# Three parts instead of six for the tile loads of a cross-interaction tower

## What was changed

The 20 tiles are loaded in three parts (0-6, 7-13, 14-19), each a group that VectorE writes to PSUM with a group that it writes to SBUF. A load waits until layer 2 has made both groups of its part, and the products of layer 1 in either group wait for the whole part. ScalarE issues its loads of the first part where it issued those of tiles 3-6, those of the second where it issued those of tiles 10-13, and those of the third where it issued those of tiles 14-17. Bytes, products and matmuls stay.

```diff
-PARTS = (SG[0], PG, SG[1], UG[0], SG[2], UG[1])
+PARTS = ((SG[0][0], PG[1]), (SG[1][0], UG[0][1]), (UG[1][0], SG[2][1]))
...
-    def part_made(n, part):
-
-        return {0: (s_ps, g_s(n, 0)), 1: (s_pu, g_pu(n, 0)), 2: (s_ps, g_s(n, 1)), 3: (s_pu, g_pu(n, 1)),
-                4: (s_ps, g_s(n, 2)), 5: (s_pu, g_pu(n, 2))}[part]
+    def wait_made(eng, n, part):
+
+        eng.wait_ge(s_ps, g_s(n, part))
+        eng.wait_ge(s_pu, g_pu(n, part))
+
+    def part_of(group):
+        return next(k for k, (a, b) in enumerate(PARTS) if a <= group[0] < b)
...
                     if i >= 2:
-                        sp.wait_ge(*part_made(AT[2, i - 2], part))
+                        wait_made(sp, AT[2, i - 2], part)
...
-                    act.wait_ge(*part_made(n, part))
+                    wait_made(act, n, part)
...
                 s_highs(n, 0)
-                load_outer(n, 0)
                 if n and ORDER[n - 1][0] == 2:
-                    load_outer(n - 1, 5)
+                    load_outer(n - 1, 2)
                 p_highs(n, 0)
                 p_highs(n, 1)
-                load_outer(n, 1)
+                load_outer(n, 0)
                 s_highs(n, 1)
-                load_outer(n, 2)
...
                 s_highs(n, 2)
-                load_outer(n, 3)
-                load_outer(n, 4)
+                load_outer(n, 1)
...
-                    part = PARTS.index(SG[k])
+                    part = part_of(SG[k])
...
-                    part = PARTS.index((a, b))
+                    part = part_of((a, b))
```

## The program it belongs to

```python
e = stack([tbl_f[ids[:, f]] for f in range(39)], axis=1)      # (1024, 39, 16)
x0, xk = e, e
for idx, (W, b) in enumerate([(w0, b0), (w1, b1), (w2, b2)]):  # 128 outputs each
    z = relu(einsum('bhd,bkd,hks->bsd', x0, xk, W) + b[None, :, None])
    if idx != 2:
        xk = z[:, :64, :]
        direct.append(z[:, 64:, :])
    else:
        direct.append(z)
z = sum(concatenate(direct, axis=1), axis=-1)
h = relu(concatenate([z, dense_ctx], axis=1) @ W_top1 + b_top1)
h = relu(h @ W_top2 + b_top2)
y = h @ W_top3
```

## Baseline

| what | value |
|---|---|
| time, median of 3 runs (lowest to highest) | 1352.78 us (1352.43 to 1352.99) |
| the profiled execution's own time | 1353.04 us |
| its span in the trace | 1351.2 us |
| TensorE busy | 1218.4 us (90% of the span) |
| VectorE busy | 1095.3 us (81%) |
| GpSimd busy | 854.9 us (63%) |
| ScalarE busy | 544.2 us (40%) |
| shares of the chain that ended last | PE 84%, DMA 5%, POOL 3%, DVE 3%, issue 2%, ACT 1% |
| queues of SyncE and ScalarE, share of 16 DMA engines | 53.6% and 26.5% |

### Its profile

One profiled execution on the slowest core, in us unless ns is written; L12 is line 12 of the kernel. 1 busy time (PEld: TensorE's weight loads), 2 busy tenths in 40 slices (PEclk: granted clock), 3 DMA queues, 4 the chain that ended last, 5 costly groups with the idle time before them and its releaser, 6 DMA issues.

```text
span 1351.2 us, 11404 instructions
## 1 busy us (share of the span) xinstructions
PE 1218.4 (90%) x3832; PEld 724.2 (54%) x3832; DVE 1095.3 (81%) x740; ACT 544.2 (40%) x575; POOL 854.9 (63%) x506
## 2 busy tenths in 40 slices
PE   0027779999999999999999999999999999999978
PEld 0014436566555656556656655565655555666546
DVE  2014669999899989998999989998999899999972
ACT  0001334444444444444444444443444444444434
POOL 6776557767676787776776767677875454552210
PEclk9997879999999999999999999999999999999989
DMA  5297398899998999899998999899999998886210
GB/s 109 31 224 185 68 210 188 188 183 179 212 193 187 200 207 192 198 199 214 196 195 184 178 207 195 188 197 206 193 199 193 219 196 187 190 188 160 58 42 1
DMA packets 203903, 234.43 MB, mean 173 GB/s; under 512 B 82818, under 2 KB 94963, under 8 KB 203844
## 3 DMA queue, kind: packets, MB, share of 16 engines
q1 hardware_dynamic: 147300, 151.41, 53.6%
q10 hardware_dynamic: 46560, 79.72, 26.5%
q0 software_dynamic: 9984, 2.58, 1.9%
HBM read 229.83 MB, written 3.81 MB: 173 GB/s over the span
## 4 chain that ended last, share of the span: by engine, by line
PE 84%; DMA 5%; POOL 3%; DVE 3%; issue 2%; ACT 1%; SPq 0%; DVEq 0%; ACTq 0%
PE z_ps L394 30%; PE z_ps L347 15%; PE z_ps L370 8%; PE z_ps L361 7%; PE z_ps L362 7%; PE z_ps L386 5%; DMA x_rep<-x_scratch 4%; PE z_ps L378 4%; PE z_ps L379 4%; POOL emb L302 3%; PE z_ps L359 2%; DVE s_low L670 1%; DVE prod L659 1%; DVE prod_ps L645 1%; POOL x_shift L310 1%
## 5 line engine op out<-in xcount | busy, mean ns | idle before, releaser
L317 POOL TENSOR_TENSOR plow<-prod,p_high 128x1024 fp32r<-128x1024 f32 x128 | 304.7, 2386 | 338.8 <-ACT p_high L505 337.5
L394 PE MATMUL z_ps<-prod,w 128*128 128x512 f32 x1024 | 460.0, 592 | 0.0
L496 ACT CAST s_high<-prod_ps 128x1536 fp32r<-128x1536 f32 (+1 forms) x192 | 249.6, 1300 | 488.1 <-DVE prod_ps L645 334.2
L659 DVE TENSOR_TENSOR prod<-x_pair,x_dup 128x2048 f32<-128x2048 f32 x192 | 438.1, 2282 | 4.0 <-DMA x_pair<-x_scratch 2.0
L645 DVE TENSOR_TENSOR prod_ps<-x_pair,x_dup 128x1536 f32<-128x1536 f32 (+1 forms) x192 | 304.2, 1584 | 78.5 <-DMA x_pair<-x_scratch 33.5
L302 POOL DMA_INDIRECT emb<-tbl,ids_all x312 | 301.8, 967 | 80.8 <-issue 73.3
L670 DVE TENSOR_TENSOR s_low<-prod_ps,s_high 128x1536 fp32r<-128x1536 f32 (+1 forms) x192 | 268.1, 1396 | 60.2 <-ACT s_high L496 60.1
L347 PE MATMUL z_ps<-x_shift,w 117*128 117x512 f32 (+1 forms) x448 | 210.3, 611 | 105.3 <-DVE x_shift L692 90.0
L394 PEld LDWEIGHTS z_ps<-prod,w 128*128 128x128 f32 x1024 | 193.7, 189 | 194.3 <-issue 184.0
L310 POOL TENSOR_TENSOR x_shift<-x_shift,x_rep 117x2048 f32<-117x2048 f32 (+1 forms) x62 | 249.5, 4028 | 22.8 <-DMA x_rep<-x_scratch 22.3
L361 PE MATMUL z_ps<-s_high,w_hi 128*128 128x512 f32 x448 | 216.1, 482 | 20.2 <-ACT s_high L496 14.4
(11 more groups left out here) (62 smaller groups left out, 535.2 us busy)
## 6 DMA issues: line engine op xcount, KB each, us to landing
x_pair<-x_scratch ACTq DMA_DIRECT2D x192, 256.0 KB, 8.9
x_pair<-x_scratch SPq DMA_DIRECT2D x96, 512.0 KB, 9.4
x_shift<-x_scratch SPq DMA_DIRECT2D x64, 546.0 KB
x_pair<-x_scratch ACTq DMA_DIRECT2D x128, 192.0 KB, 9.2
x_pair<-x_scratch SPq DMA_DIRECT2D x64, 384.0 KB, 7.8
x_shift<-x_scratch SPq DMA_DIRECT2D x32, 468.0 KB
x_pair<-x_scratch SPq DMA_DIRECT2D x64, 128.0 KB, 8.7
x_rep<-x_scratch SPq DMA_DIRECT2D x96, 78.0 KB
```

Source lines behind the costliest of these rows:

```text
L317: nc.gpsimd.tensor_tensor(plow[:, at:at + 2, :], prod[:, at:at + 2, :], p_high[:, 2 * j:2 * j + 2, :].bitcast(FP32), ALU.subtract).then_in ...
L394: last = nc.tensor.matmul(z_ps[l][:, :], w_32[:, plain_at(l, t), :], prod[:, U_SLOT[k] + t - a, :], start=False, stop=False)
L496: nc.scalar.copy(s_high[:, g % 2, 0:b - a, :], prod_ps[:, 0:b - a, :]).then_inc(s_hs, 1)
L659: nc.vector.tensor_tensor(prod[:, at:at + b - a, :], x0_pair[:, s % 2, a:b, :], x_in(l, s)[:, :].unsqueeze(1).to_broadcast([S, b - a, N]), ...
```

## Timing with the edit

The edit cost 0.83% of the run time.

The changed kernel took 1364.72 us in the median of 4 runs (1359.81 to 1366.77), beside 1352.88 us (1352.43 to 1353.16) before: a ratio of 1.0083, with a 95% interval of 1.0054 to 1.0111. It is slower by about 10 to 12 us. The profiled execution of the first occasion is the fastest of the four: it took 1359.81 us and has a span of 1358.0 us, 6.8 us more than before.

What follows compares the result with a forecast made beforehand. TensorE was taken to set the pace; ordinary-step lateness added 0 us, six store waits 0 to 8 us, nearer 0. The sum, about +0.7 us, gave 1353.5 us, with a range of 1350 to 1361 us.

Steps and rivals of the forecast that it cites:

- a wait of up to 4.2 us costs TensorE nothing: VectorE's waits for tiles, 200 to 1200 us before: six, up to 4.2 us; TensorE's weight loads never waited over 0.2 us.
- the wait grows to at most 5.5 us: Start of layer 1 after a store: tiles 3-6, wanted about 1.8 us later before, lengthen VectorE's 3.71 us wait to that bound.
- six of them give 0 to 8 us, nearer 0: Cost of six such waits, each at most 1.3 us over what is known to be swallowed, with slack in the cast.
- half of the DMA issues go: Tile loads: the change removes half of the DMA issues, for which nobody waited, and moves no bytes.
- the later issue of ScalarE's loads makes one 0.7 us late: Ordinary steps: loads of tiles 7-9 come 0.7 us late, those of 18-19 0.8 us early; 0 us on the path.
- The strongest way to the other side: Larger, later loads land some 5 us late every step; about 1 us of each of 30 reaches TensorE; slower overall: 0.25.

## Looking back

### Why the prediction was wrong, point by point

The prediction was 1353.5 us, no change that counts, with 1350 to 1361 us as its range; the kernel took 1364.72 us and, measured again, 1363.07 us, against 1352.9 and 1352.7 us before.

**The main cause** is the wait at the use in the steps with a store. There SyncE issues its tile loads only when the store has been issued, so VectorE waits for tiles at the start of layer 1 in the kernel before too, 2.9 to 4.2 us (3.6 us in the mean of six). TensorE has about 4.1 us of work in hand at that point, and those waits cost it nothing. With the change the first product waits for seven tiles instead of three; the kernel was profiled twice, and in the second profile the wait grew to 4.4 to 7.0 us (5.9 us in the mean); what exceeded about 4.1 us went on to TensorE, up to 3.1 us for one store. In that profile the six stores cost TensorE 10.9 us together; the span was 9.4 us longer, as the start-up happened to be 1.4 us shorter. Adding only the wait for tiles 3-6 to the first product of the kernel before, with all loads as they were, took it to 1360.33 us, 7.3 us more.

**That a wait of up to 4.2 us costs TensorE nothing.** Right (the longest, of 4.24 us, cost 0.1 us), and it was the key number: in the traces of the change and of the kernel with the one added wait, a wait of 4.1 us cost nothing, 5.5 to 5.6 us cost 1.1 to 1.4 us, 6.0 us cost 1.8 to 1.9 us, and 6.5 us cost 2.3 to 2.4 us.

**That in a step with a store the wait grows to at most 5.5 us, and that six of them give 0 to 8 us, nearer 0, since the cast has slack of its own.** Here the prediction failed. It had the place and the mechanism, but mis-sized the term twice. The bound of 5.5 us came from the time at which tiles 3-6 were wanted before, one product later, and took it that they would land as before. It started from the 3.71 us of one store; from the longest wait of the kernel before, 4.2 us, it would have been 6.0 us. And the tiles landed later: waits of 5.5 to 6.5 us in four of six cases in the first profile and of 5.9 to 7.0 us in five of six cases in the second. With all loads as before and only the wait added, two of six were above 5.5 us as well, at 6.0 and 6.5 us. And there was no further slack of the cast behind the 4.1 us; the excess of each wait arrived at TensorE whole, or but for 0.3 us. "Nearer 0" had no row behind it, while 6.8 to 10.9 us was measured.

**That half of the DMA issues go, which nobody waited for.** Taken as free, and it was not. A kernel with six loads, but released, issued and waited for in pairs as the change does it, took 1356.49 us where the change took 1363.07 us beside it: three larger loads instead of six cost 6.6 us. SyncE's first load of 896 KB landed 10.9 us after its issue in one step with a store; with six loads tiles 0-2 (384 KB) took 5.9 us and tiles 3-6 (512 KB) 8.5 us from their own issues. Over six stores the first product started 12.2 us after SyncE's first issue with the change and 10.6 us with six loads (12.2 and 10.4 us in a second pair of profiles). That the first seven tiles are complete later with three larger loads is shown. That the size of the first load alone does it is not shown: with only tiles 0-6 joined, the same load of 896 KB landed after 10.4 us in the mean of six stores, against 12.1 us with all parts joined, and that kernel took 1359.97 us, no more than the added wait alone. That points to the larger loads behind the first one, or to all of them together; in which way they delay it, no run here separates.

The Trainium skill's page "DMA: Bandwidth & Descriptors" (section on measured bandwidth, for loads issued from GpSimd) advises batching transfers to a MiB and more. By that rule the larger loads would have helped; here, at up to 896 KB, they did not. The time of the DMA engines for the two queues that carry the tiles was nearly the same, 78.2% of the span with the change and 78.7% with six loads, and the kernel was slower. The measurement decides: what counted was when the first tiles were complete. The same page of the Trainium skill (section on queues, rings and completion order) says that each DMA engine takes turns between the queues it has work for, and that completion is not in order of issue even for one issuing engine. For two queues the trace agrees: a ScalarE load of 448 KB issued at 779.14 us landed after 5.1 us, ahead of SyncE's load issued at 778.66 us, which took 10.9 us.

**That in ordinary steps the later issue of ScalarE's loads makes one 0.7 us late, which is swallowed.** Nearly right in its outcome, not in its size. Six loads with the later releases and issues alone took 1352.44 us (ratio 0.9996, 0.9986 to 1.0007), with waits of at most 2.1 us. With the change the lateness in ordinary steps was larger than 0.7 us, up to 4.7 us: the load that ended this wait, one of ScalarE's, landed after 14.1 us (four such loads in that stretch took 12.2 us in the median), not 10.6.

```profile
x_pair<-x_scratch ACTq DMA_DIRECT2D x1, 448.0 KB, 14.1
```

In the first profile this wait cost 0.6 us, one of 4.4 us cost 0.3 us, and the others nothing.

**The strongest way to the other side, about 1 us lost in each of 30 steps and 1383 us.** It did not come. Nearly all of the loss is in the six steps with a store, not in thirty ordinary ones.

**What partly cancelled.** Six loads as before but waited for in pairs took 1361.42 us; with the joint release and issue added, 1357.16 us on the same occasion and 1356.49 us on a later one; with three loads in place of six, 1363.07 us on that later one. The middle step gives time back: SyncE was busy issuing a store for 16.5 us in the mean with the early issues and 14.4 us with the later ones, so its tile loads started some 2 us sooner. That fits ScalarE's outer loads leaving after the store rather than during it; no run took that apart. The intervals of its two kernels overlap (ratios to the kernel before of 1.0044 to 1.0077 and 1.0021 to 1.0062), so the 4 us of this step are less sure than the 6.6 us of the last one.

### What to carry to other kernels

When loads are merged, ask first what the earliest consumer of the merged load waits for, in the worst step and not the median one: if it is waiting already, every microsecond by which the last tile lands behind the first is added to its wait. Measure the slack of the bound engine at that place (here 4.1 us), and price all of what exceeds it; slack that no row shows should not be counted. Fewer, larger DMA issues gained nothing here, where nobody waited for an issue.

### What the runs showed of the hardware beyond that

Later issue was as good as early issue here: with six loads and six waits kept, and only the releases and issues joined in pairs and so later, the store of gathered embeddings held SyncE for 14.3 us instead of 16.6 us (means of six stores), VectorE's longest wait for tiles fell from 4.2 to 2.1 us, and the kernel stayed at 1352.44 us, against 1353.04 us before. The same load of SyncE, 896 KB for tiles 0-6, landed after 10.4 us with only this part joined and after 12.1 us with the two later parts joined as well (means of six stores).
